# A graph-attention and GIN kernel: a head's moving operand in one run of 132 values, the adjacency's matmul split in two

## The chip, the cores and the metric

One core of a Trainium2 chip runs the whole program. The metric is the device time of one execution in microseconds; before the change its median over three runs is 736.48 us (736.38 to 737.12).

## The reference, cut to what matters

Two graph layers with a residual and a layer norm each, on 4096 nodes of 128 features and a 0/1 adjacency of 4096 by 4096:

```
# layer 0: attention, H = 4 heads of FH = 32 features
hp = (x @ W).reshape(n, H, FH)
s, d = einsum(hp, a_src), einsum(hp, a_dst)
e = leaky_relu(s[:, :, None] + d[:, None, :], 0.2)
attn = softmax(where(adj > 0, e, -inf), axis=2)
x = layernorm(x + elu(einsum('hij,jhf->ihf', attn, hp)))
# layer 1: two GIN branches over the same adjacency
for (x1, eps1, W1, b1), (x2, eps2, W2, b2):
    h = (2 + eps) * (adj @ x_i); three times h = relu(h @ W[l].T + b[l])
x = layernorm(x + concat(h1, h2) @ Wm.T + bm)
```

Since leaky_relu has two slopes, exp(leaky_relu(s + d)) is a product of a factor of the row and one of the column, one pair of factors where s + d > 0 and another pair elsewhere. So a head's softmax sums over neighbours become matmuls: a 0/1 matrix "neighbour and s + d > 0" for each head times the features scaled by one column factor or the other, and the adjacency itself times the features scaled by the second factor, from which the first part is taken away. A 33rd value beside each head's 32 features carries the denominator.

## The kernel before, in words

**Sizes.** P = 128, K = 4, NT = 32 tiles of 128 nodes, NC = 8 chunks of 4 tiles, G = FH + 1 = 33, HB = 4 * G = 132. The attention runs in eight stages n (the 512 output rows of a chunk). In a stage it goes through eight chunks c of input nodes, and in each through 4 x 4 pairs of tiles (t of the outputs, k of the inputs): 1024 pairs in all.

**The moving operand.** `parts` holds for each tile of input nodes the scaled features in fp16. q is the factor (0 for s + d > 0, 1 for the other), r the part of a value: the fp16 rounding (r = 0) and what it leaves (r = 1), so that two fp16 matmuls together keep the precision. After the features stands x2 of layer 1, also in two parts. A tile's row is 784 values: two of 392, one for each r, and in each the q = 0 features of the four heads (132), those of q = 1 (132) and x2 (128).

**One pair of tiles on TensorE (`attend`).** Four head matmuls (L593): the weights are the head's 0/1 matrix from `ring` (fp8), the moving operand is `head_parts`, 132 values as (q, r, g), so four runs of 33 values. Then two matmuls of the adjacency (L603), one for each r: the weights are the adjacency's tile from `maskT`, the moving operand `z_x2_part`, one run of 260 values: the q = 1 features of all heads, and x2. In the first stage's chunks 0 to 2 x2 is not ready, so there these two have 132 columns alone, and `add_x2` (L570) adds x2's part at the stage's end, 24 matmuls of 128 columns for each t. All add up in PSUM: three heads in bank 2t, the fourth head, the adjacency's 132 and x2's 128 columns in bank 2t + 1. Each matmul is issued with its own load of weights.

**The rest of the attention.** For each chunk ScalarE (L706, 9 of 16 tiles from stage 1 on) and VectorE (L1019, 7 of 16) compare s with -d into the ring of four chunk buffers, and VectorE ANDs the adjacency in (L1000, `mask_group`) and so releases the chunk to TensorE (`b_ready`). TensorE frees a buffer with the chunk's last head matmul (`b_used`). At a stage's end both engines copy the sums from PSUM and GpSimd combines them. SP moves masks and rows of s, GpSimd loads the adjacency.

**How the operand is written.** VectorE forms the product of features and factor for 8 tiles and one q (L906, L908, `product`), ScalarE writes its fp16 rounding to r = 0 (L713, `first_parts`), VectorE the rest to r = 1 (L916, `second_parts`): eight times each, in the opening and in the first stage. x2 is written so once, by L745 and L938.

**After the attention** come the layer norm and the GIN layers (L642, L624, L632), which the change does not touch.

The order of all instructions of an engine is the order of the program; semaphores alone tie the engines.

Of the kernel before, what the change touches and what calls it, by code (L numbers as in the profile page):

```python
# [22 lines left out]
F32 = mybir.dt.float32  # L23
F16 = mybir.dt.float16
# [8 lines left out]
P = 128  # L33
Q = 32
NB = P // Q
K = 4
# [6 lines left out]
PARTS = 3  # L43
# [3 lines left out]
X2_FROM = 3  # L47
# [4 lines left out]
def gat_gin_resnorm_kernel(nc, x, adj, w, a, x2, eps1, eps2, w1, b1, w2, b2, wm, bm, out):  # L52
    N, F = x.shape
    H, FH = a.shape[0], a.shape[1] // 2
    NT = N // P
# [3 lines left out]
    G = FH + 1  # L59
    HB = 4 * G  # L60
# [6 lines left out]
    with ExitStack() as ctx:  # L67
        def sb(name, shape, dt):
            return ctx.enter_context(nc.sbuf_tensor(name, shape, dt))

        def sem(name):
# [6 lines left out]

        xs = sb("xs", [P, NT, F], F32)

        parts = sb("parts", [P, NT, 2, 2 * H * G + F], F16)
        mask = sb("mask", [P, 2 * K, NB * JB], F8)
        maskT = sb("maskT", [P, 2, NC, CH], I32)
        ring = sb("ring", [P, RING, H, CH], I32)
# [30 lines left out]
        ps = ctx.enter_context(nc.psum_tensor("ps", [P, 8, 512], F32))  # L115


        group_parts = parts[:, :, :, 0:2 * H * G].rearrange("p t r (q n) -> p t r q n", q=2)
        head_parts = parts[:, :, :, 0:2 * H * G].rearrange("p t r (q h g) -> p t h q r g", q=2, h=H)
        z_x2_part = parts[:, :, :, H * G:2 * H * G + F]  # L120
        x2part = parts[:, :, :, 2 * H * G:2 * H * G + F].rearrange("p t r f -> p r t f")
        flat_parts = parts[:].rearrange("p t r n -> p (t r n)").bitcast(F32)
        xT = mask[:, K:2 * K, :].rearrange("p s j -> p (s j)").bitcast(F32)
        late = 2 * GROUP * (2 * H * G + F)
        wraw = flat_parts[:, late:late + (2 * L + 2) * P].rearrange("p (l n) -> p l n", n=P)
# [11 lines left out]
        part = [place.rearrange("p (n g) -> p n g", g=G) for place in (  # L137
            flat_sums[:, own:own + GROUP * H * G], flat_sums[:, own + GROUP * H * G:own + 2 * GROUP * H * G],
            third_part[:])]
# [112 lines left out]
        def wait_apart(eng, counts):  # L252


            for q, v in counts:
                wait(eng, q, v)
            eng.sem_inc(passed, 1)
# [79 lines left out]
        def operand_tiles(j):  # L337

            return slice(j // 2 * GROUP, (j // 2 + 1) * GROUP)
# [170 lines left out]
        def _(pe):  # L510
# [23 lines left out]
            for g in range(NC):  # L534
# [12 lines left out]
                for half in range(2):  # L547
                    for k in range(2):
                        t = g * K + 2 * half + k
# [17 lines left out]
            def add_x2(par, t, c, k, stop):  # L567

                for q in range(2):
                    mm = pe.matmul(ps[:, 2 * t + 1, HB + H * G:HB + H * G + F],  # L570
                                   maskTf8[:, par, c, t * P:(t + 1) * P, k], x2part[:, q, c * K + k, :],
                                   start=False, stop=stop and q == 1, skip_group_check=True)
                return mm

            def attend(n, par):
                first = isinstance(n, int) and n == 0
                for c in range(NC):
                    m = n * NC + c
                    if first and c % 2 == 0:
                        pe.wait_ge(second_ready, c + 2)  # L580
                    if first and c == X2_FROM:
                        pe.wait_ge(x2_second, 1)
                    wait_apart(pe, [(b_ready, m + 1)])
                    for t in range(K):
                        if c == 0:

                            wait_apart(pe, [(act_evac, n * K + (t + 1 - K)),
                                            (dve_evac, n * K + (t + 1 - K))])
                        for k in range(K):
                            cols = slice(t * P, (t + 1) * P)  # L590
                            for h in range(H):
                                bank, at = (2 * t, h * HB) if h < 3 else (2 * t + 1, 0)
                                mm = pe.matmul(ps[:, bank, at:at + HB], ringf8[:, c % RING, h, cols, k],  # L593
                                               head_parts[:, c * K + k, h],
                                               start=(c == 0 and k == 0 and (h == 0 or h == 3)),
                                               stop=(c == NC - 1 and k == K - 1), skip_group_check=True)
                            if t == K - 1 and k == K - 1:
                                mm.then_inc(b_used, 1)
                            done = c == NC - 1 and k == K - 1

                            width = H * G if first and c < X2_FROM else H * G + F
                            for r in range(2):
                                mm = pe.matmul(ps[:, 2 * t + 1, HB:HB + width],  # L603
                                               maskTf8[:, par, c, cols, k],
                                               z_x2_part[:, c * K + k, r, 0:width],
                                               start=False, stop=done, skip_group_check=True)
                        if done and first:
                            for c2 in range(X2_FROM):
                                for k in range(K):
                                    mm = add_x2(par, t, c2, k, c2 == X2_FROM - 1 and k == K - 1)  # L610
                        if done:
                            mm.then_inc(acc_done, 1)

            for n in range(NC):
                attend(n, n % 2)
# [67 lines left out]
        def _(act):  # L683
# [25 lines left out]
            def first_parts(j):  # L709

                act.wait_ge(den_cols, j + 1)
                act.wait_ge(part_ready, j + 1)
                act.activation(group_parts[:, operand_tiles(j), 0, j % 2, :],  # L713
                               part[j % PARTS].rearrange("p (t h) g -> p t (h g)", h=H),
                               ACT.Copy).then_inc(first_ready, 1)

            def compare_first():
# [16 lines left out]
                for j in range(2):  # L734
                    first_parts(j)
# [3 lines left out]
                for c in range(1, NC):  # L739
                    if c == 1:  # L740
                        for j in (2, 3):
                            first_parts(j)
                    if c == 2:
                        act.wait_ge(x2_scale, 1)
                        act.activation(x2part[:, 0], x2raw, ACT.Copy, scale=x2top[:, 2:3]).then_inc(x2_first, 1)  # L745
                    if 3 <= c < 5:
                        for j in (2 * c - 2, 2 * c - 1):
                            first_parts(j)
                    wait(act, b_used, c + (1 - RING))
                    for k, h in steps[:act_count(0, c)]:  # L750
                        last = greater(0, 0, c, k, h)
                    last.then_inc(act_steps, 1)
# [76 lines left out]
        def _(dve):  # L829
# [83 lines left out]
            def second_parts(j):  # L913

                dve.wait_ge(first_ready, j + 1)
                dve.tensor_tensor(group_parts[:, operand_tiles(j), 1, j % 2, :],  # L916
                                  part[j % PARTS].rearrange("p (t h) g -> p t (h g)", h=H),
                                  group_parts[:, operand_tiles(j), 0, j % 2, :],
                                  ALU.subtract).then_inc(second_ready, 1)

# [21 lines left out]
            def open_stage():  # L942

                product(0)
                product(1)
                turn(0, 0, 2)
                second_parts(0)
                second_parts(1)
                turn(0, 0, 3)
                product(2)  # L950
                product(3)

            def feed_first_chunk(c):

                if c == 1:
                    x2_maximum()
                    second_parts(2)
                    second_parts(3)
                    x2_scales()
                if c == 2:  # L960
                    product(4)
                    product(5)
                if c == 3:
                    x2_rest()
                if 3 <= c < 5:
                    for j in (2 * c - 2, 2 * c - 1):
                        second_parts(j)
                if c == 3:
                    for j in (6, 7):
                        product(j)  # L970
# [204 lines left out]
```

## Time and profile before

| | |
|---|---|
| median of three runs | 736.48 us |
| profiled execution | 737.38 us, its span 735.3 us |
| TensorE busy | 675.7 us (92%), 7121 matmuls |
| VectorE, ScalarE busy | 526.8 us (72%), 525.8 us (72%) |
| granted TensorE clock, mean | 0.972 |
| attention on TensorE | from 49.4 to 547 us |

Matmuls overlap in the array, so the printed duration of one is longer than the time that it adds: the distance between two starts tells the latter. Busy time of an engine is a sum over stages with different limits. Where a stage has no gap on an engine and others wait for it, that engine sets its time. "PEld" is the loading of weights, which overlaps matmuls, and "PEldq" the sequencer that feeds them.

### The profile page before, as it was taken

The numbers are of one execution on the slowest core, as the hardware profiler recorded it, in microseconds if no ns is written. First come the engines' busy times: TensorE is split into PE (matmuls) and PEld (weight loads), VectorE is DVE, ScalarE is ACT, GpSimd is POOL, SyncE is SP. The second block draws the span as 40 slices with busy tenths as digits, with TensorE's granted clock in tenths as the row PEclk, the third lists the DMA queues.
The fourth block names the chain that finished last, engine by engine and source line by source line (L and its number), as shares of the span: only waits on it lengthen the run. The fifth ranks groups of instructions, "written<-read, shape, count | busy, mean of one in ns | idle before, by whom it ended". The sixth has DMA issues, their size and how long they took to land.

```text
span 735.3 us, 16942 instructions
## 1 busy us (share of the span) xinstructions
PE 675.7 (92%) x7121; PEld 554.6 (75%) x7121; DVE 526.8 (72%) x875; ACT 525.8 (72%) x743; POOL 229.8 (31%) x237
## 2 busy tenths in 40 slices
PE   4537599899999999999999999999999999999994
PEld 3537599799999999999999999999984454544542
DVE  1898976998999899899899899989876011111102
ACT  1799997999989999998999898999622233222223
POOL 4000960529509427445653251441411000000000
PEclk9858899999999999999999999999999999999999
DMA  8991999907905913931950100010014103333001
GB/s 176 92 221 74 85 128 212 109 2 200 104 2 179 109 17 119 143 43 45 195 65 1 59 16 2 2 30 2 2 70 189 29 15 144 143 144 128 16 15 29
DMA packets 33062, 61.67 MB, mean 84 GB/s; under 512 B 4576, under 2 KB 26464, under 8 KB 30560
## 3 DMA queue, kind: packets, MB, share of 16 engines
q0 software_dynamic: 18432, 16.79, 24.6%
q1 hardware_dynamic: 14560, 43.85, 18.0%
q8 instruction: 56, 0.92, 0.5%
q14 instruction: 14, 0.11, 0.0%
HBM read 94.11 MB, written 16.84 MB: 151 GB/s over the span
## 4 chain that ended last, share of the span: by engine, by line
PE 87%; DVE 4%; issue 2%; POOL 0%; ACT 0%; DVEq 0%; ACTq 0%
PE ps L593 33%; PE ps L603 30%; PE ps L642 15%; PE ps L624 6%; PE ps L632 2%; DVE ring L1019 2%; DVE ring L1000 1%; PE ps L570 1%; DVE x2top L924 1%; PE ps L650 0%; POOL x2top L468 0%; DVE stats L1132 0%; DVE sums L1128 0%; ACT s_all L815 0%; DVE moments L1136 0%
## 5 line engine op out<-in xcount | busy, mean ns | idle before, releaser
L706 ACT ACTIVATE ring<-s_all,dbig 128x512 fp8e4<-128x512 f32 x590 | 432.7, 860 | 28.6 <-PE ps L593 27.0
L593 PE MATMUL ps<-parts,ring 128*128 128x132 f16 x4096 | 416.9, 223 | 36.3 <-DVE ring L1000 27.9
L603 PE MATMUL ps<-parts,maskT 128*128 128x260 f16 (+1 forms) x2048 | 390.1, 272 | 0.0
L593 PEld LDWEIGHTS ps<-parts,ring 128*128 128x128 fp8e4 x4096 | 325.3, 98 | 63.5 <-issue 37.2
L1019 DVE TENSOR_SCALAR ring<-s_all,dneg 128x512 uint8<-128x512 f32 x434 | 226.5, 616 | 19.3 <-PE ps L593 19.3
L603 PEld LDWEIGHTS ps<-parts,maskT 128*128 128x128 fp8e4 x2048 | 162.8, 98 | 0.0
L1000 DVE TENSOR_TENSOR ring<-ring,maskT 128x2048 int32<-128x2048 int32 x64 | 151.8, 2373 | 5.4 <-ACT ring L706 5.2
L1128 DVE TENSOR_TENSOR sums<-ps,xs 128x512 f32<-128x512 f32 x8 | 5.5, 692 | 133.2 <-PE ps L632 133.2
L642 PE MATMUL ps<-maskT,mask 128*128 128x512 fp8e4 x384 | 89.6, 387 | 0.0
L460 POOL DMA_DIRECT2D mask<-in_adj_dram x128 | 78.9, 635 | 31.0 <-DVE parts L938 18.6
L820 ACT ACTIVATE s_all<-ps,bias 128x512 f32<-128x512 f32 x48 | 33.0, 687 | 60.9 <-PE ps L624 60.9
L642 PEld LDWEIGHTS ps<-maskT,mask 128*128 128x128 f16 x384 | 36.8, 96 | 52.3 <-issue 6.8
L294 POOL TENSOR_TENSOR sums<-sums 128x264 f32<-128x264 f32 x29 | 23.1, 823 | 119.6 <-ACT sums L762 78.7
L624 PE MATMUL ps<-s_all,wt 128*128 128x512 f32 x96 | 45.3, 596 | 4.2 <-ACT s_all L815 4.2
L317 POOL TENSOR_TENSOR sums<-sums,rden 128x512 f32<-128x512 f32 (+1 forms) x8 | 7.7, 968 | 130.3 <-DVE rden L986 130.3
L877 DVE STREAM_TRANSPOSE maskT<-mask 128x1024 int32<-128x1024 int32 x32 | 39.3, 1228 | 0.4 <-DVE hscale L895 0.3
L823 ACT ACTIVATE std<-moments,ln_eps 128x4 f32<-128x4 f32 x8 | 2.4, 297 | 49.7 <-DVE moments L1136 49.7
L624 PEld LDWEIGHTS ps<-s_all,wt 128*128 128x128 f32 x96 | 17.6, 188 | 21.5 <-issue 10.0
L642 PE MATMUL ps<-ring,mask 128*128 128x512 fp8e4 x128 | 30.9, 387 | 0.0
L977 DVE COPY sums<-ps 128x392 f32<-128x392 f32 x32 | 16.9, 559 | 17.4 <-PE ps L603 10.3
L642 PEld LDWEIGHTS ps<-ring,mask 128*128 128x128 f16 x128 | 12.3, 96 | 18.7 <-issue 5.1
L497 POOL TENSOR_TENSOR xs<-xs,sums 128x512 f32<-128x512 f32 (+1 forms) x8 | 22.4, 2805 | 4.8 <-ACT sums L756 3.6
(112 smaller groups left out, 354.1 us busy)
## 6 DMA issues: line engine op xcount, KB each, us to landing
mask<-in_adj_dram POOLq DMA_DIRECT2D x128, 128.0 KB, 13.7
mask_words<-maskT SPq DMA_DIRECT2D x6, 2048.0 KB, 7.5
maskT<-mask_words SPq DMA_DIRECT2D x4, 2048.0 KB, 9.1
s_all<-s_rows SPq DMA_DIRECT2D x7, 1024.0 KB, 10.4
ring<-mask_words SPq DMA_DIRECT2D x2, 2048.0 KB, 10.9
xs<-in_x_dram SPq DMA_DIRECT2D x8, 256.0 KB, 6.7
mask<-in_L_gnn_x_dram SPq DMA_DIRECT2D x4, 512.0 KB, 7.4
x_sums<-sums SPq DMA_DIRECT2D x8, 256.0 KB, 9.1
```

What stands on the lines that cost most here:

```text
L294: last = eng.tensor_tensor(full[:, t, :, 0:4:2, :], full[:, t, :, 0:4:2, :], full[:, t, :, 1:4:2, :], ALU.add)
L460: pool.dma_start(mask[b * Q:(b + 1) * Q, n % 2 * K + t, :].rearrange("w (b j) -> w b j", b=NB), adj_v[n, t, b]).then_inc(adj_landed[n % 2 ...
L497: pool.tensor_tensor(rows_of(xs, n, tiles), rows_of(xs, n, tiles), neg[:, t0:t1], ALU.add).then_inc(combined, 1)
L593: mm = pe.matmul(ps[:, bank, at:at + HB], ringf8[:, c % RING, h, cols, k], head_parts[:, c * K + k, h], start=(c == 0 and k == 0 and (h == ...
L603: mm = pe.matmul(ps[:, 2 * t + 1, HB:HB + width], maskTf8[:, par, c, cols, k], z_x2_part[:, c * K + k, r, 0:width], start=False, stop=done ...
L624: pe.matmul(ps[:, 4 + q, :], wt[:, q * L + l, :], hid[:, 2 * q + l % 2, :], start=True, stop=True).then_inc(mlp_done, 1)
L642: pe.matmul(ps[:, 2 * par, :], ypart[:, c, q, k, :], masks[:, c, :, k], start=(c == 0 and k == 0 and q == 0), stop=(c == NC - 1 and k == K ...
L706: return act.activation(ringf8[:, c % RING, h, :, k], s_all[:, par, h, :], ACT.Relu, bias=dbig[:, c * K + k, h:h + 1], scale=STEP_GAIN, sa ...
L820: act.activation(hid[:, 2 * q + (l + 1) % 2, :], ps[:, 4 + q, :], ACT.Relu, bias=bias[:, q * L + l:q * L + l + 1]).then_inc(hid_ready, 1)
L877: dve.transpose(maskT[:, par, :, t * P:(t + 1) * P].rearrange("p c (b i) -> p b c i", b=NB), mask[:, par * K + t, :].bitcast(I32).rearrang ...
L1000: dve.tensor_tensor(ring[:, c % RING], ring[:, c % RING], maskT[:, par, c:c + 1, :].to_broadcast([P, H, CH]), ALU.bitwise_and).then_inc(b_ ...
L1019: last = dve.tensor_scalar(ring8[:, c % RING, h, :, k], s_all[:, par, h, :], dneg[:, c * K + k, h:h + 1], MASK_BYTE, ALU.is_gt, ALU.mult)
```

## The change

A tile's row of `parts` is laid out anew: the four heads first, each with its 132 values (q, r, g) in one run, then x2's two parts. The row stays at 784 values. A head's matmul reads one run of 132. The adjacency's features of q = 1 now stand as four runs of 33 values, one for each head, 132 values apart, and no longer beside x2. So its matmul of 260 columns becomes one of 132 columns (L603's place) and one of 128 by `add_x2`: eight matmuls a pair of tiles for six, except in the first stage's chunks 0 to 2. `first_parts` and `second_parts` write the same values to the new places.

```diff
-        parts = sb("parts", [P, NT, 2, 2 * H * G + F], F16)
+        parts = sb("parts", [P, NT, H * HB + 2 * F], F16)
...
-        group_parts = parts[:, :, :, 0:2 * H * G].rearrange("p t r (q n) -> p t r q n", q=2)
-        head_parts = parts[:, :, :, 0:2 * H * G].rearrange("p t r (q h g) -> p t h q r g", q=2, h=H)
-        z_x2_part = parts[:, :, :, H * G:2 * H * G + F]
-        x2part = parts[:, :, :, 2 * H * G:2 * H * G + F].rearrange("p t r f -> p r t f")
-        flat_parts = parts[:].rearrange("p t r n -> p (t r n)").bitcast(F32)
+        group_parts = parts[:, :, 0:H * HB].rearrange("p t (h q r g) -> p t r q h g", h=H, q=2, r=2)
+        head_parts = parts[:, :, 0:H * HB].rearrange("p t (h n) -> p t h n", h=H)
+        x2part = parts[:, :, H * HB:].rearrange("p t (r f) -> p r t f", r=2)
+        flat_parts = parts[:].rearrange("p t n -> p (t n)").bitcast(F32)
...
-                            width = H * G if first and c < X2_FROM else H * G + F
                             for r in range(2):
-                                mm = pe.matmul(ps[:, 2 * t + 1, HB:HB + width],
+                                mm = pe.matmul(ps[:, 2 * t + 1, HB:HB + H * G],
                                                maskTf8[:, par, c, cols, k],
-                                               z_x2_part[:, c * K + k, r, 0:width],
+                                               group_parts[:, c * K + k, r, 1],
                                                start=False, stop=done, skip_group_check=True)
+                            if not first or c >= X2_FROM:
+                                mm = add_x2(par, t, c, k, done)
...
                 act.activation(group_parts[:, operand_tiles(j), 0, j % 2, :],
-                               part[j % PARTS].rearrange("p (t h) g -> p t (h g)", h=H),
+                               part[j % PARTS].rearrange("p (t h) g -> p t h g", h=H),
                                ACT.Copy).then_inc(first_ready, 1)
...
                 dve.tensor_tensor(group_parts[:, operand_tiles(j), 1, j % 2, :],
-                                  part[j % PARTS].rearrange("p (t h) g -> p t (h g)", h=H),
+                                  part[j % PARTS].rearrange("p (t h) g -> p t h g", h=H),
                                   group_parts[:, operand_tiles(j), 0, j % 2, :],
                                   ALU.subtract).then_inc(second_ready, 1)
```

## Rows read from the trace of the kernel before

**Rows 1.** The page's chain of waits: shares of the span by engine, by line.
```profile
PE 87%; DVE 4%; issue 2%; POOL 0%; ACT 0%; DVEq 0%; ACTq 0%
PE ps L593 33%; PE ps L603 30%; PE ps L642 15%; PE ps L624 6%; PE ps L632 2%; DVE ring L1019 2%; DVE ring L1000 1%; PE ps L570 1%; DVE x2top L924 1%; PE ps L650 0%; POOL x2top L468 0%; DVE stats L1132 0%; DVE sums L1128 0%; ACT s_all L815 0%; DVE moments L1136 0%
```
**Rows 2.** Windows: length, busy PE, PEld, DVE, ACT, POOL (second row PE alone), clock, DMA.
```profile
232.00:293.00 61.00, 61.00 (x794) 57.52 (x792) 56.95 (x84) 56.68 (x81) 32.67 (x32) 1.00 0.57 103
...
142.00:546.00 404.00, 404.00 (x5239) 1.00 0.35 62
```
**Rows 3.** The sequencers' waits at L257, 142 to 546 us: ns min/median/max, first and last start.
```profile
L257 PEldq EVENT_SEMAPHORE  x81: 51/51/51, 145.3 to 545.9; - x81
```
**Rows 4.** Timeline of TensorE, stages 2 to 4: start us, us until the group's end, count.
```profile
176.30 0.28 PE L593 MATMUL ps<-parts,ring 128*128 128x132 f16 x2
...
300.15 0.38 PE L603 MATMUL ps<-parts,maskT 128*128 128x260 f16 x2
300.37 0.40 PE L593 MATMUL ps<-parts,ring 128*128 128x132 f16 x4
...
302.22 0.40 PE L593 MATMUL ps<-parts,ring 128*128 128x132 f16 x4
...
302.93 0.38 PE L603 MATMUL ps<-parts,maskT 128*128 128x260 f16 x2
303.15 0.34 PE L593 MATMUL ps<-parts,ring 128*128 128x132 f16 x3
```
**Rows 5.** Timeline of TensorE, first stage, chunk 2, adjacency of 132 columns.
```profile
69.92 0.40 PE L593 MATMUL ps<-parts,ring 128*128 128x132 f16 x4 [0.58 <-issue]
...
70.27 0.41 PE L593 MATMUL ps<-parts,ring 128*128 128x132 f16 x4
...
75.26 0.40 PE L593 MATMUL ps<-parts,ring 128*128 128x132 f16 x4
```
**Rows 6.** Timeline of TensorE, end of the first stage, x2's block.
```profile
116.49 1.50 PE L570 MATMUL ps<-parts,maskT 128*128 128x128 f16 x24
117.83 0.41 PE L593 MATMUL ps<-parts,ring 128*128 128x132 f16 x4
```
**Rows 7.** TensorE's sequencer at L257, 69 to 76 us, the waits before and after chunk 2.
```profile
L257 PEldq EVENT_SEMAPHORE  x2: 1737/5390/9044, 68.1 to 74.6; - x2
```
**Rows 8.** Timeline of VectorE, first stage, the AND that releases chunk 3.
```profile
81.29 2.28 DVE L1000 TENSOR_TENSOR ring<-ring,maskT 128x2048 int32<-128x2048 int32 x1
```
**Rows 9.** The chain in order of time at half clock: start us, us, what.
```profile
83.67 0.60 PE ps L593 x4
84.27 0.43 PE ps L603 x2
84.70 0.44 PE ps L593 x4
```
**Rows 10.** The chain in order of time, from the first stage to the second.
```profile
126.23 1.35 PE ps L570 x24
...
128.09 6.39 DVE ring L1019 x7
...
137.67 0.55 PE ps L593 x4
```
**Rows 11.** Groups by line and shape on VectorE: busy us, mean ns, idle before.
```profile
L916 DVE TENSOR_TENSOR parts<-sums,parts 128x1056 f16<-128x1056 f32 x6 | 7.3, 1244 | 0.0
...
L1120 DVE TENSOR_TENSOR xs<-xs,bm_all 128x4096 f32<-128x4096 f32 x1 | 4.4, 4426 | 0.0
...
L908 DVE TENSOR_TENSOR sums<-maskT,sums 128x1024 f32<-128x1024 f32 x6 | 7.3, 1218 | 0.0
...
L299 DVE TENSOR_TENSOR sums<-sums 128x396 f32<-128x396 f32 x1 | 0.7, 689 | 0.0
```
**Rows 12.** DMA queues, 170 to 246 us: packets, MB, share of 16 engines.
```profile
q8 instruction: 8, 0.13, 0.7%
```
**Rows 13.** Timeline of the weight loads in a pair of stage 4.
```profile
300.26 0.33 PEld L593 LDWEIGHTS ps<-parts,ring 128*128 128x128 fp8e4 x4
```

## The prediction

> **What bounds the kernel now.** Read the chain of waits first: 87% of the span on it is TensorE, and 63% is two lines, L593 (the heads) and L603 (the adjacency) [rows 1]. Then the windows by stage: from 142 to 546 us TensorE is busy in all of 404.00 us at a granted clock of 1.00, while in a middle stage of 61 us ScalarE is busy 56.68 and VectorE 56.95 [rows 2]. Then the waits that TensorE's sequencer meets there: 81, each of 51 ns, so none holds it up [rows 3]. In this stretch nothing but TensorE sets the time; another engine takes over only if a stage of 61.0 us fell to about 57, some 7%.
>
> So the question is what one pair of tiles costs TensorE, and this is read from the distance between starts, because the printed duration of a matmul overlaps its neighbours'. From 176.30 to 302.22 us there are 17 chunks of 16 pairs: 125.92 / 272 = 462.9 ns a pair [rows 4]. From the start of the two adjacency matmuls to the next head is 0.22 us each time (300.15 to 300.37, 302.93 to 303.15): 110 ns for one of 260 columns. The four heads have the rest, 242.9 ns, 60.7 each.
>
> At full clock a column takes 1/2.4 ns, so 260 columns are 108.3 ns and 110 is 1.7 over it. A head has 132 columns, 55.0 ns, and is 5.7 over. Its operand is read in four runs of 33 values.
>
> **The change part by part.**
>
> *Heads, four a pair.* Their 132 values now stand in one run. The trace has that price: in the first stage's chunks 0 to 2 the adjacency's matmul has 132 columns in one run. At full clock such pairs start every 356.0 ns (69.92 to 75.26, 15 pairs), or 356.4 without the first, which follows a wait (70.27 to 75.26, 14 pairs) [rows 5]. Less the heads' 242.9 that leaves 113.1 to 113.5 for two: 56.7 each, again 1.7 over the columns. Four heads: 226.8 in place of 242.9, -16.1 ns.
>
> *Adjacency, two a pair of 132 columns.* They now read four runs of 33, each 264 bytes after the last. The trace shows no matmul with this very pattern. The nearest row is the head's: same columns, same run length, same three breaks, 60.7. Below it is bounded by the price in one run, 56.7. Above, if a break cost twice what it cost the heads (4.0 ns for three), by 64.7. I take 60.7: two make 121.4.
>
> *x2, two a pair of 128 columns.* They now are matmuls of their own. The row for them is the block at the end of the first stage: 24 start within 116.49 to 117.83 us, 55.8 each [rows 6]. Two make 111.7. All 24 add to the same 128 columns of PSUM, so adding back to back to one place holds nothing up.
>
> Sum of a pair: 226.8 + 121.4 + 111.7 = 459.9 for 462.9, -3.0 ns. The columns stay 1048; a saving of breaks on four matmuls pays for breaks on two and the fixed cost of two.
>
> *Can eight be fed for six?* Each matmul brings its weight load. The sequencer's record in chunk 2 answers: the wait before it starts at 68.1 us and holds 1.74, to 69.84, and the wait after it is reached at 74.6 (the one of 9.04 us) [rows 7]. In some 4.7 us the sequencer passed on 96 matmuls with their loads, 49 ns a matmul at most. The new pair needs 459.9 / 8 = 57.5. Here the Trainium skill speaks against the change: "TensorE: Matmul & The Clock Gate", section "Back-to-back issue gap", gives about 81 ns a matmul of 128 columns for a sustained stream with loads. By that rule eight would take some 648 ns, +185 a pair; the trace's 55.8 and 56.7 with a load each contradict it.
>
> *Where it counts.* 1024 pairs less the 48 of the first stage's chunks 0 to 2 get the split. Those 48 are not on the path: VectorE's AND of 81.29 us, which ends at 83.57, sets TensorE's next start at 83.67 [rows 8, 9]. Of the first stage's other 80 pairs about 4 run at a granted clock of half, where a pair's heads take 0.44 us and its adjacency 0.43, just 528 and 520 columns at 1.2 GHz [rows 9]: no excess to save, and none to add. That leaves 76. They pass on, since the chain goes from TensorE's last block of the stage (126.23) to VectorE's next steps (128.09) and back [rows 10]. The second stage's chunk 0 (16 pairs) lies beside that VectorE work, up to 137.67, and 4 more pairs run at half clock: 108 of 128 count. Stages 2 to 7 count whole, 768. Together 952 x -3.0 ns = -2.9 us.
>
> *The writes of the split halves.* ScalarE's L713 and VectorE's L916 write (and L916 reads) runs of 33 where they had 132. L916 is 1244 ns for 1056 values and L1120 4426 for 4096, both in long runs [rows 11]: 1.05 ns a value and 0.14 us fixed. By that 1024 values take 1211, and L908, which writes them in runs of 32, is 1218. So I cost the short runs at zero. The dearer end is L299, 689 ns for 396 values in 12 runs of 33, where the line gives 553: 136 over for 12 runs, 0.36 us for 32. Six of the eight L916 lie before 83.57 in VectorE's order (two for each of the operand's first three groups): at most +2.2 us. L713 runs beside VectorE. A gain has nothing to come from.
>
> *More instructions to fetch.* 976 x 2 = 1952 matmuls and as many loads. In 76 us 8 fetches moved 0.13 MB [rows 12]; a quarter to a third more is 10 or 11. The code is written out in a line, so the order is known; I take nothing.
>
> Sum: the profiled execution is 737.38 us (735.3 of span, 2.1 around it), so 734.5; the median is 0.90 lower, 736.48, so the forecast for it is 733.6.
>
> **Rivals.**
>
> *The heads' excess isn't the layout.* If 60.7 came from their place (the weights of the ring, the bank of PSUM), heads keep 242.9, the adjacency is 2 x 56.7, x2 111.7: 468.0, +5.1 ns a pair, x 952 = +4.9 us: 741.3, slower. With f for the share of the excess that layout explains, a pair changes by 5.1 - 8.1 f ns, so it decides where f is under 0.63. For it: all four heads read the ring, neither other group does. Against: loads run one matmul ahead. The ring's begin at 300.26 [rows 13], 0.11 after 300.15, so under the second adjacency matmul, and in the narrow pairs that one costs 56.7 all the same. The same section of the skill's page has a formula, N/2.4 + 2.5 ns, that knows no layout: 57.5 a head, 110.8, 55.8. By it a pair goes from 451.6 to 456.6, +5.0. The trace's 60.7 and 56.7 for the same 132 columns disagree with it.
>
> *The new pattern is free.* Heads 226.8, adjacency 113.4, x2 111.7: 451.9, -11.0 ns, -10.5 us: 726.0. For it: two loops for three in its pattern. Against: its runs are as short as the heads'.
>
> *The short runs slow VectorE's opening.* +2.2 us against -2.9: 735.8, no change that can be told. For it: VectorE has no idle time there. Against: L908.
>
> *The feed fails.* If a matmul could not come faster than the present mean of 462.9 / 6 = 77 ns, eight take 617, +154 ns, +147 us: 883. Against: [rows 5 to 7], all faster.
>
> **Numbers.** The priced case 0.74, of which 0.08 ends within 0.2%, should the breaks cost a little more; short runs 0.08; free pattern 0.05; heads not the layout 0.11; feed or fetch 0.02. A measurement of this kernel tells about 0.2%, 1.5 us. Faster: 0.66 + 0.05 = 0.71. Same: 0.08 + 0.08 = 0.16. Slower: 0.13. The priced case by itself spans 731.7 to 735.5: an adjacency that pays three quarters of its breaks' price or five quarters of it moves the pair by 2.0 ns, 1.9 us, either way. The range takes in the short runs and part of the free pattern: 730.0 to 737.0.
>
> **What would show it.** The heads' group start to start near 0.227 us; the adjacency's two near 0.121; x2's two at 0.112; a pair at 0.460, a stage's 128 pairs 0.4 us shorter; the sequencer's waits still 51 ns; ScalarE and VectorE as now; L916 still near 1.24 us; the part after attention as long as before. Heads that stay at 0.243 prove the forecast wrong; so does a gap between matmuls with no cause in another engine.

## The result, and the profile after

The change made the kernel slower. Its median is 744.17 us (740.45 to 744.91, six runs) beside 737.01 us of the kernel before: a ratio of 1.0073 (95% interval 1.0049 to 1.0097). A second set of runs gave 1.0068 (1.0044 to 1.0092). The forecast was 733.6 us, faster, with a range of 730.0 to 737.0. The profiled execution is 740.45 us with a span of 738.3, 3.0 over the span before.

First what stayed. The two lines of the page's chain of waits (L592 now has the heads, L601 the adjacency, L569 x2), a middle stage (busy PE, PEld, DVE, ACT, POOL, clock, DMA) and the sequencer's waits:

```profile
PE 87%; DVE 5%; issue 2%; ACT 0%; DVEq 0%; ACTq 0%
PE ps L592 32%; PE ps L601 16%; PE ps L642 15%; PE ps L569 15%; PE ps L624 6%; PE ps L632 2%; DVE ring L1019 2%; DVE ring L1000 1%; DVE x2top L924 1%; PE ps L650 0%; DVE stats L1132 0%; DVE parts L916 0%; DVE sums L1128 0%; ACT s_all L815 0%; DVE moments L1136 0%
```

```profile
232.00:293.00 61.00, 61.00 (x1050) 61.00 (x1048) 57.26 (x82) 56.32 (x80) 31.24 (x32) 1.00 0.56 103
```

```profile
L256 PEldq EVENT_SEMAPHORE  x80: 51/51/51, 145.5 to 548.8; - x80
```

TensorE still sets the time alone [rows 1, 2], and no wait holds up its sequencer [rows 3]: it was never short of instructions, though it has 1050 matmuls in the 61 us for 794 before. The weight loads (the third figure) went from 57.52 us to 61.00 of 61. Loads overlap each other (1048 of some 98 ns in 61 us), and eight matmuls with their loads pass in 454.4 ns in a run below (w128adj), so they don't set the pair's time either. So the matmuls themselves take longer. The timeline of TensorE (start, us until the group's end, count), beside [rows 4]:

```profile
175.90 0.40 PE L592 MATMUL ps<-parts,ring 128*128 128x132 f16 x4
176.14 0.28 PE L601 MATMUL ps<-parts,maskT 128*128 128x132 f16 x2
...
300.28 0.28 PE L601 MATMUL ps<-parts,maskT 128*128 128x132 f16 x2
300.40 0.27 PE L569 MATMUL ps<-parts,maskT 128*128 128x128 f16 x2
300.51 0.40 PE L592 MATMUL ps<-parts,ring 128*128 128x132 f16 x4
300.74 0.28 PE L601 MATMUL ps<-parts,maskT 128*128 128x132 f16 x2
...
302.84 0.40 PE L592 MATMUL ps<-parts,ring 128*128 128x132 f16 x4
```

From 175.90 to 302.84 are 272 pairs: 466.7 ns each for 462.9. The adjacency's two take 0.12 us (300.28 to 300.40), x2's two 0.11 (to 300.51), as forecast. The four heads take 0.24 (300.51 to 300.74 is 0.23 by rounding), where 0.227 was forecast. Rows of two decimals don't part the heads, so here are means of the distance from each start to the next, over all pairs between 150 and 535 us of each profiled execution, in ns and in the order in which the matmuls run. A row is named by its run; the experiments below say what each run is:

```
                 pairs  pair   heads                    adjacency      x2
before            830   462.9  61.9 60.4 60.3 60.3      110.0 110.0    (with it)
after             824   466.7  57.6 61.8 56.7 60.3      60.3  60.2     54.7 55.2
splitonly         821   467.9  62.5 60.5 60.3 60.3      56.7  56.7     55.2 55.8
headmask          823   466.7  57.5 61.7 56.7 60.5      59.7  60.1     55.1 55.4
shift8            827   464.8  56.7 57.4 61.7 56.7      62.0  60.4     55.0 55.0
pad136            836   460.0  57.3 57.7 57.3 57.7      60.7  59.3     55.0 55.0
order0213         834   461.5  57.5 57.5 60.0 56.7      59.6  59.9     55.1 55.2
pad140            833   461.7  57.5 60.0 56.7 56.7      59.9  60.3     55.1 55.5
pad140_0321       833   461.7  57.5 60.0 56.7 57.0      59.6  60.4     55.1 55.5
mstart            836   460.0  57.3 57.7 57.3 57.7      60.7  59.3     55.0 55.0
mm128             845   455.0  55.5 58.1 55.0 55.9      61.2  59.3     55.0 55.0
headonly          850   451.7  57.5 57.5 60.0 56.7      110.0 110.0    (with it)
w130adj           823   466.9  56.7 60.8 59.4 59.3      59.9  60.2     55.1 55.4
w130gap           836   459.8  56.7 56.7 56.7 56.7      62.5  60.0     55.2 55.5
w128adj           847   454.4  55.8 55.8 55.9 55.9      60.0  60.9     55.1 55.1
```

In the changed kernel heads 0 and 2 fell to 57.6 and 56.7, near the forecast price of 56.7, and heads 1 and 3 did not: 236.3 for 242.9, where 226.8 was forecast.

The pairs explain 952 x 3.75 ns = 3.6 us, while the medians differ by 7.2. By the mean granted clock, 0.972 or some 0.968, the runs of either kernel stand in two groups, between the kernels 4.0 us (741.3 for 737.3) and 5.2 us (744.7 for 739.6) apart, and the medians differ by more because 9 of the changed kernel's 13 runs are of the lower group, but 19 of the 46 runs of the kernel before that stand beside the experiments. Whether the change has a part in this share wasn't settled. Where the lower clock comes from shows in windows of the last stretch (columns as above) and in twelve matmuls of it on TensorE's timeline, for the changed kernel's first profile and then its second, of span 742.7:

```profile
547.00:715.00 168.00, 166.61 (x763) 81.06 (x761) 36.50 (x120) 44.14 (x69) 5.75 (x10) 1.00 0.27 97
...
722.00:736.00 14.00, 7.82 (x28) 3.70 (x28) 4.04 (x18) 4.92 (x8) 0.00 (x0) 0.95 0.09 23
```

```profile
721.97 5.79 PE L624 MATMUL ps<-s_all,wt 128*128 128x512 f32 x12 [2.81 <-ACT s_all L815]
```

```profile
547.00:715.00 168.00, 166.61 (x782) 81.94 (x780) 37.08 (x121) 44.03 (x70) 5.75 (x10) 1.00 0.28 97
...
722.00:736.00 14.00, 10.62 (x28) 4.96 (x28) 2.58 (x12) 5.57 (x9) 0.00 (x0) 0.76 0.08 19
```

```profile
723.53 8.57 PE L624 MATMUL ps<-s_all,wt 128*128 128x512 f32 x12 [2.81 <-ACT s_all L815]
```

Up to 715 us the busy times are alike, though the second profile comes to these matmuls 1.6 us later (721.97 and 723.53). In the last 14 us it has a mean granted clock of 0.76 for 0.95. There the last chunk's layers go back and forth between TensorE, ScalarE and VectorE, and in the second profile part of them runs at the lower of the two levels, 1.2 GHz (a granted clock of 0.50 from 722.8 to 729.4 us): the same twelve matmuls take 8.57 us for 5.79, 2.8 of the 4.3 us between the two spans. Before them TensorE had been idle for 2.81 us in both profiles.

### The profile page after: what moved, and what is told of

It reads as the page before. It is cut to its first block, busy times and chain, and to the rows that moved or that the text cites. A ratio compares the mean times of both kernels' runs of the same rounds, so it can differ in the third digit from the quotient of the medians.

```text
span 738.3 us, 20846 instructions
## 1 busy us (share of the span) xinstructions
PE 678.6 (92%) x9073; PEld 584.4 (79%) x9073; DVE 529.1 (72%) x875; ACT 527.0 (71%) x743; POOL 226.2 (31%) x237
## 4 chain that ended last, share of the span: by engine, by line
PE 87%; DVE 5%; issue 2%; ACT 0%; DVEq 0%; ACTq 0%
PE ps L592 32%; PE ps L601 16%; PE ps L642 15%; PE ps L569 15%; PE ps L624 6%; PE ps L632 2%; DVE ring L1019 2%; DVE ring L1000 1%; DVE x2top L924 1%; PE ps L650 0%; DVE stats L1132 0%; DVE parts L916 0%; DVE sums L1128 0%; ACT s_all L815 0%; DVE moments L1136 0%
## 5 line engine op out<-in xcount | busy, mean ns | idle before, releaser
L592 PE MATMUL ps<-parts,ring 128*128 128x132 f16 x4096 | 411.1, 223 | 36.1 <-DVE ring L1000 27.6
L592 PEld LDWEIGHTS ps<-parts,ring 128*128 128x128 fp8e4 x4096 | 281.4, 99 | 36.9 <-issue 36.9
L601 PE MATMUL ps<-parts,maskT 128*128 128x132 f16 x2048 | 292.1, 224 | 0.0
L569 PE MATMUL ps<-parts,maskT 128*128 128x128 f16 x2048 | 273.3, 219 | 0.0
L601 PEld LDWEIGHTS ps<-parts,maskT 128*128 128x128 fp8e4 x2048 | 162.7, 98 | 0.0
L569 PEld LDWEIGHTS ps<-parts,maskT 128*128 128x128 fp8e4 x2048 | 159.0, 97 | 0.0
L459 POOL DMA_DIRECT2D mask<-in_adj_dram x128 | 76.0, 611 | 32.0 <-DVE parts L938 19.4
```

What stands on the lines that cost most here:

```text
L459: pool.dma_start(mask[b * Q:(b + 1) * Q, n % 2 * K + t, :].rearrange("w (b j) -> w b j", b=NB), adj_v[n, t, b]).then_inc(adj_landed[n % 2 ...
L601: mm = pe.matmul(ps[:, 2 * t + 1, HB:HB + H * G], maskTf8[:, par, c, cols, k], group_parts[:, c * K + k, r, 1], start=False, stop=done, sk ...
```

## The experiments

The question is why a head in one run of 132 values costs 59.1 ns in the mean, when the same 132 columns in one run cost the adjacency 56.7 in [rows 5]. Every head's run is 264 bytes, 16 and a half times 16. The theories are numbered in the expectations. Ten of the fourteen versions ran once; the readings rest on the prices in the table, not on these single times.

**Padding.** Each head gets 136 places for its 132 values (272 bytes).

```diff
+        HP = 136
-        parts = sb("parts", [P, NT, H * HB + 2 * F], F16)
+        parts = sb("parts", [P, NT, H * HP + 2 * F], F16)
...
-        head_parts = parts[:, :, 0:H * HB].rearrange("p t (h n) -> p t h n", h=H)
+        head_parts = parts[:, :, 0:H * HP].rearrange("p t (h n) -> p t h n", h=H)[:, :, :, 0:HB]
```

> The changed kernel with each head's 132 values padded to 136, so that every head begins at a multiple of 16 bytes (heads 1 and 3 begin at 8 past one in the changed kernel). Before this run the changed kernel's trace gives start to start 57.6, 61.8, 56.7, 60.3 ns for heads 0 to 3, a pair of 466.7. Theory 1 (where a run begins: heads 1 and 3 pay for beginning 8 bytes past a multiple of 16): heads 1 and 3 fall to 57, pair 458 to 459, median some 7.5 us under the changed kernel. Theory 2 (the load of the ring's weights that runs beside a head) and theory 3 (the place in PSUM or in the order of the pair): heads 1 and 3 stay at 60 to 62, pair 466 to 467, median as the changed kernel's.

Measured: 735.62 us against 737.76, ratio 0.9965 (0.9947 to 0.9984). Its timeline of TensorE:

```profile
175.96 0.39 PE L594 MATMUL ps<-parts,ring 128*128 128x132 f16 x4
...
302.00 0.39 PE L594 MATMUL ps<-parts,ring 128*128 128x132 f16 x4
302.23 0.28 PE L603 MATMUL ps<-parts,maskT 128*128 128x132 f16 x2
302.35 0.27 PE L571 MATMUL ps<-parts,maskT 128*128 128x128 f16 x2
302.46 0.39 PE L594 MATMUL ps<-parts,ring 128*128 128x132 f16 x4
```

274 pairs in 126.04 us are 460.0 ns, the pair that the prediction had summed (459.9), and heads take 0.23. Theories 2 and 3 miss it: nothing but the place of the operand was changed.

**Moving all heads by 8 bytes**, still 264 apart.

```diff
-        head_parts = parts[:, :, 0:H * HB].rearrange("p t (h n) -> p t h n", h=H)
+        head_parts = parts[:, :, 4:4 + H * HB].rearrange("p t (h n) -> p t h n", h=H)
```

> The changed kernel with all heads moved by 8 bytes, so that heads 0 and 2 begin 8 bytes past a multiple of 16 and heads 1 and 3 at one. Theory 1: the prices change places, heads 0 and 2 at 60 to 62 ns, heads 1 and 3 at 57, pair 466 to 468. Theories 2 and 3: the order of prices stays, 57.6, 61.8, 56.7, 60.3.

Measured: 741.97 us in one run, and the dear place moved, as neither the weights nor the place in the pair would have it, but theory 1 is wrong too: head 0 now begins off a multiple of 16 and is cheap (56.7), head 2 alone is dear (61.7).

**The heads' weights from the adjacency.**

```diff
-                                mm = pe.matmul(ps[:, bank, at:at + HB], ringf8[:, c % RING, h, cols, k],
+                                mm = pe.matmul(ps[:, bank, at:at + HB], maskTf8[:, par, c, cols, k],
```

> The changed kernel with the adjacency's tile as the weights of the heads' matmuls too (the heads' own 0/1 matrices are left out of the product), so that no matmul loads weights from the ring. Theory 2: all heads at 56 to 58 ns, pair 457 to 459. Theories 1 and 3: heads 1 and 3 stay at 60 to 62, pair 466 to 467.

Measured: 57.5, 61.7, 56.7, 60.5 (740.70 us in one run). Theory 2 is out.

**The split alone**, in the layout of before.

```diff
-                                mm = pe.matmul(ps[:, 2 * t + 1, HB:HB + width],
+                                mm = pe.matmul(ps[:, 2 * t + 1, HB:HB + H * G],
...
-                                               z_x2_part[:, c * K + k, r, 0:width],
+                                               z_x2_part[:, c * K + k, r, 0:H * G],
...
+                            if not first or c >= X2_FROM:
+                                mm = add_x2(par, t, c, k, done)
```

> The kernel before with its layout, so heads in four runs of 33 and the adjacency's features in one run, but the adjacency's matmul of 260 columns split into 132 and 128 as in the change. Heads stay at 242.9 ns in all theories. By the price of the first stage's narrow pairs the adjacency's two take 113 to 114 and x2's two 110 to 112: pair 466 to 468. By theory 1 the adjacency's runs, which begin 8 bytes past a multiple of 16, pay as heads 1 and 3 do, 121 for two: pair 473 to 476.

```profile
176.17 0.41 PE L593 MATMUL ps<-parts,ring 128*128 128x132 f16 x4
...
302.04 0.40 PE L593 MATMUL ps<-parts,ring 128*128 128x132 f16 x4
```

Measured: 747.86 us in one run, at a mean granted clock of 0.966. In this timeline 269 pairs take 125.87 us, 467.9 ns: the split by itself costs 5.0 a pair, as the prediction's prices have it (5.1). Its runs begin 8 bytes past a multiple of 16 and are cheap (56.7), which speaks against theory 1 again.

**The order of the heads.** In the changed kernel head 0 ends at byte 264 and head 1 begins there, in the same 16 bytes (256 to 271); head 1 ends at 528, a multiple of 16; head 2 ends at 792 and head 3 begins there, again in the same 16. With 8 bytes more the only such boundary between heads is that of 1 and 2. Just these were dear. Theory 4 says so, and the order 0, 2, 1, 3 parts the neighbours without moving a value.

```diff
-                            for h in range(H):
+                            for h in (0, 2, 1, 3):
```

> The changed kernel, its layout untouched, with the heads of a pair in the order 0, 2, 1, 3. Known so far: padding every head to 272 bytes brought the pair from 466.7 to 460.0 ns, and moving all heads by 8 bytes moved the dear place from head 1 to head 2 and left head 0 cheap. Theory 1 (a run that begins 8 bytes past a multiple of 16 is dear, whatever came before): heads 1 and 3 stay at 60 to 62, pair 466 to 467. Theory 4 (a run is dear only where it begins in the 16 bytes in which the matmul just before it ended its run): no head follows its neighbour in memory any more, all four at 56 to 58, pair 459 to 461, median some 6 us under the changed kernel. Theory 5 (a run that ends inside 16 bytes and one that begins inside 16 bytes, in succession, whether the same 16 or not): heads 2 and 1 come in succession so, head 1 at 60 to 62, pair 462 to 465.

Measured: 737.07 us against 738.89, ratio 0.9981 (0.9965 to 0.9997), pair 461.5. Head 3 fell from 60.3 to 56.7, head 1 from 61.8 to 60.0 alone. The pair lies near theory 4's sum, the single head as in theory 5.

**280 bytes a head**, in two orders.

> The changed kernel with heads padded to 140 values (280 bytes), in the order 0 to 3: heads 1 and 3 begin 8 bytes past a multiple of 16 again, and head 0 and 2 end so, but the next run begins in other 16 bytes than those in which the last one ended. Theory 4: all heads at 56 to 58 ns, pair 459 to 461. Theories 1 and 5: heads 1 and 3 at 60 to 62, pair 464 to 467.

> Heads padded to 280 bytes in the order 0, 3, 2, 1. In the order 0 to 3 head 1 cost 60.0 and head 3, in the same relation to its forerunner, 56.7. Theory 5 with the exception bound to head 3's address: head 3 at 56.7 again and head 1 at 60. With the exception bound to the last head before the adjacency: head 3, now second, at 60 and head 1, now last, at 56.7. Heads 0 and 2 at 56.7 to 57.5 by both.

Measured: 738.71 and 737.75 us, one run each; both orders have 60.0 in the second place and 56.7 to 57.0 in the last two, whichever head stands there. Theory 1 is out, and theory 5 holds in one of two places. So an excess of some 3 ns on one head of four remains that is bound to the sequence, not to a head's address.

**One part alone: heads in one run, the adjacency still 260 columns.** The heads run in the order 0, 2, 1, 3 here too, so that none follows its neighbour.

```diff
-                            for h in range(H):
+                            for h in (0, 2, 1, 3):
...
-                                               group_parts[:, c * K + k, r, 1],
+                                               parts[:, c * K + k, at:at + width],
```

> One part of the change alone: heads in one run each, in the order 0, 2, 1, 3, but the adjacency and x2 as one matmul of 260 columns in one run, as before. There is no place for such an operand beside the heads', so it reads 260 values out of the heads' instead: the adjacency's and x2's sums are left out, the work on TensorE is that of the kernel before. By theory 4: heads 226 to 231 ns, adjacency 220, pair 446 to 451, some 12 us under the kernel before at the same granted clock. By theory 1: heads 236, pair 456, some 6.5 us under it.

```profile
175.80 0.39 PE L592 MATMUL ps<-parts,ring 128*128 128x132 f16 x4
...
301.82 0.39 PE L592 MATMUL ps<-parts,ring 128*128 128x132 f16 x4
302.05 0.38 PE L603 MATMUL ps<-parts,maskT 128*128 128x260 f16 x2
```

Measured: 725.63 us in one run, 279 pairs in 126.02 us, 451.7 ns. This is what the heads' new place is worth in this order, when the adjacency doesn't pay for it: 11.2 ns a pair. In the changed kernel's own order it was 6.6 (236.3 for 242.9).

**The changed kernel again.**

> The changed kernel again, beside the others on the same chip. Heads 236 ns and pair 466.7 as in its first trace. At the same granted clock 3.6 us (952 pairs of 3.75 ns) over the kernel before; the rest of the 7.2 us between the medians is runs at a lower granted clock, 0.968 for 0.972, and comes and goes with their share in either kernel.

Measured: 743.28 us, the same pair to a hundredth of a ns. At the same granted clock 3.6 us were expected, and 4.0 and 5.2 were measured, as told above.

**Padding and 8 bytes**, and the same with 128 columns.

> The changed kernel with heads padded to 272 bytes and all moved by 8, so that every head begins 8 bytes past a multiple of 16 and ends at one. Theory 5 (dear is a run that begins inside 16 bytes after one that ended inside 16 bytes; from a run that ended at a multiple of 16 any beginning is cheap): no head follows such an end, all four at 56.7 ns, pair 456 to 458, 3.2 us under the padding alone and some 6 us under the kernel before at the same granted clock. Theory 1 (any run that begins so is dear): all four at 60 to 62, pair 470 to 476, slower than the changed kernel.

> The kernel of the last run with heads of 128 columns instead of 132 (the last four values of each head are left out), so that every head both begins and ends 8 bytes past a multiple of 16, and each head but the first follows such an end, in other 16 bytes. A matmul of 128 columns that begins and ends at multiples of 16 takes 55.0 to 55.8 ns in the traces so far. Theory 5: head 0 at 55 to 56, heads 1 to 3 at 58 to 62 each. Theory 4 (only the very same 16 bytes matter): all four at 55 to 56.

Measured: mstart has 734.9 us against 737.26, ratio 0.9958 (0.9941 to 0.9975), not to be told from the padding alone (0.9965). Its prices are those of the padding alone to a hundredth, 57.3 and 57.7 by turns, so moving all heads by 8 bytes does nothing where no two share their 16 bytes. Theory 1 (60 to 62) is far out, theory 5 (56.7) missed too. mm128 (730.79 us in one run) has 55.5, 58.1, 55.0, 55.9: theory 5 wanted three dear heads, theory 4 none; one of four is.

**The boundary by itself.** Heads of 130 columns read from adjoining runs, so that all three boundaries fall inside 16 bytes; from runs with gaps, so that none does; and 128 columns adjoining, where every boundary is a multiple of 16.

```diff
-                                mm = pe.matmul(ps[:, bank, at:at + HB], ringf8[:, c % RING, h, cols, k],
-                                               head_parts[:, c * K + k, h],
+                                mm = pe.matmul(ps[:, bank, at:at + 130], ringf8[:, c % RING, h, cols, k],
+                                               parts[:, c * K + k, h * 130:h * 130 + 130],
```

> The changed kernel with heads of 130 columns read from runs that adjoin, so that each of heads 1 to 3 begins inside the 16 bytes in which its forerunner ended (at 260, 520 and 780 bytes); the values are not the heads' own, so the heads' sums are left out. 130 columns without any excess would be 55.8 ns. Theory 4 (a matmul is dear where it begins in the 16 bytes in which the one before it ended): head 0 near 56, heads 1 to 3 all at 59 to 62, heads 236 to 242. Theory 6 (the excess follows the place in the sequence, not the shared 16 bytes): as in the changed kernel two of the four are dear, or another set, heads under 236.

> The same with 130 columns from 0, 272, 544 and 16 bytes of the tile's row: no head begins in the 16 bytes where the one before it ended; the heads' sums are left out. Theory 4: 223 to 227 ns for the four, with at most one head some 3 ns above 55.8 to 56.7, as in the runs with padding. Theory 6: the same set is dear as in the run with adjoining runs.

> The same with 128 columns from adjoining runs, 256 bytes apart, so that every run ends and begins at a multiple of 16 although the runs adjoin; the heads' sums are left out. Theory 4: all four at 55.0 to 56.0 ns, heads 220 to 223. If it were enough that runs adjoin: heads 1 to 3 dear, at 58 and more.

Measured: adjoining, 56.7 and then 60.8, 59.4, 59.3; with gaps four times 56.7; 128 adjoining, four times 55.8 to 55.9. The times, one run each, are 743.29, 735.26 and 730.45 us. This is theory 4 in each of the twelve places; the last sum alone, 223.4, is a little over the 223 expected. TensorE's timelines of the first two:

```profile
200.36 0.34 PE L592 MATMUL ps<-parts,ring 128*128 128x130 f16 x3
...
318.01 0.40 PE L592 MATMUL ps<-parts,ring 128*128 128x130 f16 x4
```

```profile
200.10 0.39 PE L592 MATMUL ps<-parts,ring 128*128 128x130 f16 x4
...
317.80 0.39 PE L592 MATMUL ps<-parts,ring 128*128 128x130 f16 x4
```

117.65 us are 252 pairs of 466.9 ns in the one, 117.70 us 256 pairs of 459.8 in the other. The matmuls, their widths and their order are the same; only the places they read from differ.

The Trainium skill, in "SBUF — State Buffer", section "Door 1: The DMA port swizzle", says that SBUF has lines of 16 bytes and that an access that crosses into a new line pays. The unit of 16 bytes agrees with the runs here: boundaries at 264 and 520 bytes of a row, multiples of 8, are dear, and runs that end at 260 and 532 and go on at 272 and 544 are cheap, though one of these two steps stays within the same 32 bytes, whichever multiple of 16 the row begins at. That the second of two matmuls pays for beginning in the line in which the first ended the page does not say; the runs here show it, and they don't show how it comes about.

## Why the prediction was wrong

**What bounds the kernel: right.** TensorE alone, no wait, the sequencer ahead all the time.

**The term that failed: heads, four a pair.** "Four heads: 226.8 in place of 242.9" measured 236.3. The price of 56.7 was right for what the row showed, one run of 132 values that follows other data [rows 5]. It was carried to four runs that adjoin in memory and are read one after the other, and no row of before had that. Unlike the adjacency's price, it was given no upper bound. The runs show 4.6 to 6.3 of the missing 9.5 ns to be the two shared boundaries: the order alone takes the heads to 231.7, padding to 230.0. The other 3.2 to 4.9 stayed in each version of 132 columns in which no 16 bytes are shared. With padding all four heads bear a part of it: they cost 57.5 in the mean, 2.5 over the 55.0 of their columns, where the row that the price came from is 1.7 over. Heads of 130 columns with gaps (56.7 for 54.2) and of 128 (55.8 for 53.3) are 2.5 over too. Why a head costs these 0.8 ns more than the adjacency's one run isn't shown; headmask, where the heads have the adjacency's weights at unchanged prices, gives no sign that it is the weights.

**Adjacency and x2: right in size.** 121.4 forecast and 120.5 measured; 111.7 and 109.9. By sum 226.8 + 121.4 + 111.7 became 236.3 + 120.5 + 109.9 = 466.7: from -3.0 to +3.75 ns.

**Feeding eight for six: right.** Eight matmuls a pair came every 58.3 ns in the mean (466.7 / 8), in mm128 every 56.9. The rule of 81 ns that the prediction takes from the Trainium skill ("TensorE: Matmul & The Clock Gate", section "Back-to-back issue gap") is contradicted again.

**Where it counts: right.** The opening and the step into the second stage, in the chain in order of time (start, us, what), beside [rows 9] and [rows 10]:

```profile
83.28 0.60 PE ps L592 x4
...
127.98 6.39 DVE ring L1019 x7
...
137.56 0.60 PE ps L592 x4
```

Chunk 3 starts 0.4 us earlier than before, and the second stage's chunk 1 0.1. Between these two points the loss is 0.28 us, as 76 pairs of 3.75 ns make it; the rest comes after. 952 pairs of 3.75 ns are the 3.6 us; the profiled executions differ by 3.0, with that early start in between, whose cause wasn't looked for.

**The writes of short runs: right on VectorE, of no account on ScalarE.**

```profile
L916 DVE TENSOR_TENSOR parts<-sums,parts 128x1056 f16<-128x1056 f32 x6 | 7.3, 1245 | 0.0
L713 ACT ACTIVATE parts<-sums 128x1056 f16<-128x1056 f32 x6 | 6.7, 1119 | 2.1 <-DVE sums L908 1.9
```

L916 is as before [rows 11]; ScalarE's L713 went from 1075 to 1119 ns, beside VectorE's work.

**The rivals.** The slower one, that the heads' excess isn't their layout, came nearest by its number (741.3) but not by its cause: the heads fell wherever boundaries were parted, and by its own measure 6.6 of 16.1 ns is a share of 0.41, under the 0.63 below which the change loses. The old excess is the layout's, but the new layout has one of its own. The new pattern wasn't free (120.5 for 113.4), and neither the short runs nor the feed held anything up. The chance of 0.13 for slower was too small for a term of four matmuls with a single row behind it.

## What to carry to other kernels

A price read for one matmul belongs to what ran before it too: operands that are read in succession should not meet inside the same 16 bytes, so pad a run to a multiple of 16 or change the order. Here 8 bytes a head turned a loss of 0.7% into a gain of 0.35%. Where one change helps four matmuls and costs two, run each part alone, but don't add the parts up: the split alone showed +5.0 ns a pair and the heads alone, in the order 0, 2, 1, 3, -11.2, while both together in that order gave -1.4 (order0213). The rest is the adjacency read in runs of 33, 119.5 ns for 113.3, which neither part alone has.

## What the hardware showed that was not expected

- A matmul whose moving operand begins in the 16 bytes in which the operand of the one before it ended: 2.6 to 5 ns more, of some 57 (w130adj beside w130gap, shift8, the changed kernel).
- Beginning 8 bytes past a multiple of 16 costs nothing by itself: mstart and pad136 agree in every place.
- An excess of 3 ns on one head of four, in the second or third place, where no 16 bytes are shared (order0213, headonly, both orders of pad140, mm128). Its cause is open.
- A matmul of 132 columns read as four runs of 33, with 56.7 in one run: 59.3 to 62.5 ns where the runs are evenly spaced (the adjacency after the change), 60.3 to 62.5 where they stand in two groups of two (the heads before it). What moves the price within these bounds wasn't looked for.
